# Four attention layers on eight cores: weight splitting moved between engines, all loop orders changed

## The edit

The low parts of all six weight halves of the first pair of layers are made on VectorE (two were before), straight from the unscaled weight. The six scalings of the second pair move from VectorE to ScalarE. The weight loads are issued in another order and, in part, other slots. The bias of the exponentials is the constant `LOG_W` in place of a tile filled by GpSimd. The loops of all engines have a new order, over slots -12 to 21 in place of -10 to 20; the weighted sums of MHA, for one, are taken in slot m + 4 for all banks, where they were in m + 3 (banks 0 and 1) and m + 4 (bank 2). The diff, cut to its core (the loops of ScalarE and GpSimd, and most of the others, are left out):

```diff
-    FIRST_SLOT, LAST_SLOT = -10, 21
+    FIRST_SLOT, LAST_SLOT = -12, 22
...
+    LOG_W = float(np.log(W_P))
...
-    HALVES = [(0, 1), (0, 0), (1, 0), (1, 1), (2, 1), (2, 0), (3, 0), (3, 1), (4, 0), (4, 1), (5, 0), (5, 1)]
-    ACT_SCALED = [(0, 1), (1, 0), (1, 1), (2, 1)]
-    DVE_SCALED = [(3, 0), (3, 1), (4, 0), (4, 1), (5, 0), (5, 1)]
-    DVE_LOW = [(0, 0), (2, 0)]
-    POOL_LOW = [(0, 1), (1, 0), (1, 1), (2, 1), (3, 0), (3, 1), (4, 1), (4, 0), (5, 0), (5, 1)]
+    HALVES = [(0, 1), (0, 0), (1, 0), (1, 1), (2, 0), (2, 1), (3, 1), (3, 0), (4, 0), (4, 1), (5, 0), (5, 1)]
+    ACT_SCALED = [(3, 1), (3, 0), (4, 0), (4, 1), (5, 0), (5, 1)]
+    DVE_SCALED = []
+    DVE_LOW = [(0, 0), (0, 1), (1, 0), (1, 1), (2, 0), (2, 1)]
+    POOL_LOW = [(3, 1), (3, 0), (4, 0), (4, 1), (5, 0), (5, 1)]
...
-            pool.memset(log_w[:, :], float(np.log(W_P))).then_inc(sems["consts"], 1)
...
-                act.activation(p_parts[:, h0:h1, HI, 0:S], probs_m[:, h0:h1, :], ACT.Exp, bias=log_w[:, :],
+                act.activation(p_parts[:, h0:h1, HI, 0:S], probs_m[:, h0:h1, :], ACT.Exp, bias=LOG_W,
                                scale=MHA_SCALE).then_inc(sems["pm_hi"], 1)
```

More of the change, by code:

```diff
@@ L120, in slot_uses @@
         uses = []
-        if n == 1:
-            uses += [("mk", 7, 0)]
-        if 0 <= n + 8 < NB:
-            uses += [("ct", n + 8, 0)]
+        if is_item(n):
+            uses += [("sg", n, 0)]
+        if n == -2:
+            uses += [("mk", 4, 0)]
+        if is_item(n):
+            uses += [("vp", n, 0)]
+            uses += [("sg", n, 1)]
+        if n == 1:
+            uses += [("v", 0, 0)]
+        if is_item(n - 5):
+            uses += [("to", n - 5, 1)]
+        if is_item(n):
+            uses += [("sg", n, 2)]
+        if 0 <= n - 3 < ITEMS - 1:
+            uses += [("v", *divmod(one_more_value(n - 3), 2))]
+        if n == -7:
+            uses += [("mk", 1, 0)]
+            uses += [("mk", 2, 0)]
         if is_item(n - 2):
+            uses += [("mq", n - 2, 0)]
             uses += [("mq", n - 2, 1)]
-        if FOUR <= n + 2 < ITEMS:
-            uses += [("mk", (n + 2) // FOUR * NOC + 2 * ((n + 2) % FOUR), 0)]
         if is_item(n - 4):
-            uses += [("om", n - 4, 2)]
-            uses += [("to", n - 4, 0)]
+            uses += [("om", n - 4, 0)]
         if n == 0:
             uses += [("mk", 6, 0)]
+        if is_item(n + 1):
+            uses += [("q", n + 1, 0)]
+        if n == 1:
+            uses += [("v", 0, 1)]
+        if is_item(n - 4):
+            uses += [("om", n - 4, 1)]
+            uses += [("om", n - 4, 2)]
         if is_item(n - 1):
@@ L137, in slot_uses @@
             uses += [("sm", n - 2, k) for k in range(SB)]
+        if 0 <= n - 3 < ITEMS - 1 and (n - 3) % 2:
+            uses += [("v", *divmod(second_value(n - 3), 2))]
+        if is_item(n - 1):
+            uses += [("ot", n - 1, 0)]
+        if n == -7:
+            uses += [("mk", 3, 0)]
+        if FOUR <= n + 3 < ITEMS:
+            uses += [("mk", (n + 3) // FOUR * NOC + 2 * ((n + 3) % FOUR), 0)]
+        if 0 <= n + 11 < NB:
+            uses += [("ct", n + 11, 0)]
         if is_item(n + 2):
@@ L154, in slot_uses @@
[L154 to L162, removed]
+        if NB <= n - 5 < ITEMS:
+            uses += [("ym", n - 5, 0)]
+        if FOUR <= n + 3 < ITEMS:
+            uses += [("mk", (n + 3) // FOUR * NOC + 2 * ((n + 3) % FOUR) + 1, 0)]
@@ L163, in slot_uses @@
+        if 0 <= n - 5 < NB:
+            uses += [("ym", n - 5, 0)]
+        if n == -8:
+            uses += [("mk", 0, 0)]
         if is_item(n - 1):
             uses += [("yg", n - 1, 0)]
[L165 to L173, removed]
@@ L473, in _ @@
[L473 to L484, removed]
@@ new lines, in _ @@
+                if n == 3:
+                    load_biases()
+                if is_item(n - 1):
+                    turn_low_g(n - 1, 0)
+                if n == -3:
+                    load_gqa(sp, 1)
+                if is_item(n - 1):
+                    turn_low_g(n - 1, 1)
+                if n == -3:
+                    load_mha(3)
+                if n == 4:
+                    load_mha(4)
+                if NB <= n - 6 < ITEMS:
+                    store(n - 6)
+                if n == -6:
+                    load_mha(1)
@@ new lines, in _ @@
+                if is_item(n - 3):
+                    turn_m(n - 3, 0)
+                    turn_m(n - 3, 1)
+                if n == -10:
+                    load_streams(0, FIRST, sems["load_first"])
+                if n == -9:
+                    load_mha(0)
+                if is_item(n):
+                    turn_high_g(n)
+                if n == -10:
+                    load_gqa(sp, 0)
+                if n == -9:
+                    load_streams(FIRST, FOUR, sems["load_next"])
+                if n == -6:
+                    load_streams(FOUR, NB, sems["load_rest"])
+                    load_mha(2)
@@ L500, in _ @@
+                if n == 4:
+                    move_values(0)
+                if n == 5:
+                    load_mha(5)
+                if is_item(n - 3):
+                    turn_m(n - 3, 2)
+                if 0 <= n - 3 < ITEMS - 1 and (n - 3) % FOUR:
+                    move_values(one_more_value(n - 3) // 2)
             sp.wait_ge(sems["stored"], 16 * NB)
@@ new lines, in _ @@
+                if n == -7:
+                    bias_rows()
+                if is_item(n - 3):
+                    probs_low_m(n - 3, 0)
+                if is_item(n + 1):
+                    square_low(n + 1)
+                    spread_keys(n + 1)
+                if is_item(n):
+                    inverse_norm(n)
+                if n == 1:
+                    context_parts(1)
+                if n == 11:
+                    split_half(5, 1)
+                if n == 1:
+                    values_low(0)
@@ L685, in _ @@
+                if n == 7:
+                    split_half(4, 0)
+                if n == 5:
+                    split_half(3, 0)
+                if is_item(n - 3):
+                    probs_low_m(n - 3, 1)
+                if n == -11:
+                    load_tokens()
+                if is_item(n + 2):
+                    x_high_g(n + 2)
+                if n == -6:
+                    context_parts(0)
                 if is_item(n):
                     pack_values(n)
-                if n == -1:
-                    context_parts(0)
@@ L733, in _ @@
[L733 to L737, removed]
-                    split_half(5, 0)
-                if is_item(n + 1):
-                    probs_low_g(n + 1, 0)
-                    probs_low_g(n + 1, 1)
+                if is_item(n - 3):
+                    probs_low_m(n - 3, 2)
+                if n == 2:
+                    values_low(1)
+                if is_item(n + 2):
+                    x_low_g(n + 2)
@@ new lines, in _ @@
+                if n == 2:
+                    split_half(3, 1)
+                if n == -11:
+                    value_ones()
+                if is_item(n - 4):
+                    residual_m(n - 4)
+                if n == 8:
+                    split_half(4, 1)
+                if n == 9:
+                    split_half(5, 0)
+                if 0 <= n - 3 < ITEMS - 1:
+                    values_low(one_more_value(n - 3))
+                if is_item(n):
+                    probs_low_g(n, 0)
@@ L742, in _ @@
+                if 0 <= n - 3 < ITEMS - 1 and (n - 3) % 2:
+                    values_low(second_value(n - 3))
         @block.scalar
@@ new lines, in _ @@
+                if is_item(n - 1):
+                    exponential_g(n - 1)
+                if n == 1:
+                    split_keys_values_g(1)
+                if n == -7:
+                    split_half(1, 0)
+                if n == -1:
+                    keys_m(0, 4)
+                if n == 2:
+                    high_values_m(1)
+                if is_item(n - 2):
+                    turned_out_g(n - 2)
+                if n == 3:
+                    scale_half(3, 0)
+                if 0 <= n - 4 < ITEMS - 1 and (n - 4) % 2:
+                    high_values_m(second_value(n - 4))
@@ new lines, in _ @@
+                if n == 6:
+                    scale_half(4, 0)
+                if 0 <= n - 4 < ITEMS - 1 and (n - 4) % 2:
+                    copy_values_m(second_value(n - 4))
+                if FOUR <= n + 2 < ITEMS:
+                    keys_m((n + 2) // FOUR, 2 * ((n + 2) % FOUR))
+                if n == 2:
+                    copy_values_m(1)
+                if is_item(n + 1):
+                    keys_values(n + 1)
+                if is_item(n - 3):
+                    high_exponential_m(n - 3, 0)
@@ new lines, in _ @@
+                if n == 7:
+                    split_half(4, 1)
+                if n == 8:
+                    scale_half(4, 1)
+                if n == -7:
+                    keys_m(0, 0)
+                if FOUR <= n + 2 < ITEMS:
```

(155 more changed lines are left out.)

402 lines of the change are left out of this document (89 added, 313 removed).

## What the kernel has to compute

```python
def gqa(x, cond, wq, wk, wv, wo, norm_w):            # layers 0, 2
    xn = x * rsqrt(mean(x * x, -1) + 1e-5) * norm_w
    q, k, v = heads(xn @ wq), heads(cond @ wk), heads(cond @ wv)
    attn = softmax(q @ k.T * 8 ** -0.5)
    return x + (attn @ v) @ wo

def mha(x, cond, mask_A, mask_B, Wq, Wk, Wv, Wo, bo, tok_A, tok_B):   # layers 1, 3
    q, k, v = heads(x @ Wq), heads(cond @ Wk), heads(cond @ Wv)
    bias[:, tok_A] = -20 * (1 - mask_A); bias[:, tok_B] = -20 * (1 - mask_B)
    attn = softmax(q @ k.T * 64 ** -0.5 + bias)
    return (attn @ v) @ Wo + bo + x
```

## Baseline

| | before |
|---|---|
| time, median of 3 | 275.13 us |
| profiled execution: its own time | 275.19 us |
| span of its slowest core (core 1) | 273.4 us |
| spans of the eight cores | 267.5 to 273.4 us |
| mean granted TensorE clock, core 1 | 0.969 of full speed |
| TensorE busy | 231.4 us (85%) |
| VectorE busy | 230.9 us (84%) |
| ScalarE busy | 221.8 us (81%) |
| GpSimd busy | 215.8 us (79%) |
| the chain that ended last: TensorE, VectorE, GpSimd, DMA | 57%, 11%, 10%, 10% |

### One profiled run, no edit

One profiled execution on the slowest core, in us unless ns is written; L12 is line 12 of the kernel. 1 busy time (PEld: TensorE's weight loads), 2 busy tenths in 40 slices (PEclk: granted clock), 3 DMA queues, 4 the chain that ended last, 5 costly groups with the idle time before them and its releaser, 6 DMA issues.

```text
span 273.4 us, 10741 instructions; the slowest of 8 cores (267.5 to 273.4 us)
## 1 busy us (share of the span) xinstructions
PE 231.4 (85%) x4072; PEld 196.0 (72%) x4072; DVE 230.9 (84%) x598; ACT 221.8 (81%) x450; POOL 215.8 (79%) x310
## 2 busy tenths in 40 slices
PE   1107954688999997999899999999999999899595
PEld 1105743476788976898788888988897988698584
DVE  3821899698999999999799999999999899857752
ACT  2577897397999996999699989998989799859532
POOL 8189779297999998599799997789997869676230
PEclk9999996598999999999999999999999999999989
DMA  4965622736779996969896978999989999997980
GB/s 94 245 168 158 183 48 53 156 113 134 93 139 177 139 177 98 156 116 226 173 148 125 133 139 103 134 130 158 137 139 143 133 137 145 165 140 144 121 165 19
DMA packets 118824, 37.62 MB, mean 138 GB/s; under 512 B 111955, under 2 KB 117185, under 8 KB 118773
## 3 DMA queue, kind: packets, MB, share of 16 engines
q1 hardware_dynamic: 118645, 36.93, 80.7%
q0 software_dynamic: 128, 0.00, 0.0%
HBM read 7.85 MB, written 0.52 MB: 31 GB/s over the span
## 4 chain that ended last, share of the span: by engine, by line
PE 57%; DVE 11%; POOL 10%; DMA 10%; issue 7%; ACT 2%; SPq 2%; POOLq 0%; ACTq 0%; DVEq 0%
PE ring L1381 34%; DMA turned<-p_parts 7%; PE ring L1578 6%; PE ring L1507 6%; PE ring L1562 3%; DMA turned<-in_mask_S_fk_dram 2%; PE ring L1442 2%; PE ring L1457 2%; POOL p_parts L532 2%; POOL wk_m L532 2%; DVE early L1245 1%; DVE max_g L1170 1%; POOL p_parts_g L532 1%; DVE probs_g L1177 1%; DVE wq_r L1034 1%
## 5 line engine op out<-in xcount | busy, mean ns | idle before, releaser
L532 POOL TENSOR_TENSOR p_parts_g<-probs_g,p_parts_g 128x640 f16<-128x640 f32 (+1 forms) x32 | 42.9, 1363 | 13.3 <-ACT probs_g L840 13.3
L532 POOL TENSOR_TENSOR p_parts<-probs_m,p_parts 128x462 f16<-128x462 f32 (+1 forms) x48 | 45.2, 946 | 9.3 <-ACT probs_m L899 9.3
L1381 PE MATMUL ring<-ctx_four,wk_m 128*128 128x308 f16 x192 | 34.0, 316 | 15.0 <-POOL wk_m L532 11.9
L1381 PE MATMUL ring<-wv_m,ctx_four 128*103 128x512 f16 (+1 forms) x144 | 36.8, 393 | 2.6 <-DVE wv_m L1031 2.6
L1381 PEld LDWEIGHTS ring<-ctx_four,wk_m 128*128 128x128 f16 x192 | 18.8, 103 | 21.6 <-issue 12.1
L893 ACT ACTIVATE p_parts<-probs_m,log_w 128x462 f16<-128x462 f32 (+1 forms) x48 | 30.7, 639 | 1.9 <-DMA turned<-p_parts 1.7
L899 ACT ACTIVATE probs_m<-probs_m,log_w 128x462 f32<-128x462 f32 (+1 forms) x48 | 30.2, 630 | 0.0
L1381 PEld LDWEIGHTS ring<-wv_m,ctx_four 128*103 128x103 f16 (+1 forms) x144 | 18.2, 131 | 13.0 <-issue 4.0
L1214 DVE TENSOR_REDUCE max_m<-ring 128x6 f32<-128x462 f32 (+1 forms) x48 | 26.4, 578 | 0.8 <-PE ring L1507 0.7
L532 POOL TENSOR_TENSOR v_tile<-v_copy,v_tile 103x512 f16<-103x512 f32 (+1 forms) x24 | 27.0, 1127 | 0.0
L1381 PEld LDWEIGHTS ring<-v_tile,turned 77*128 77x128 f16 x576 | 21.1, 98 | 7.7 <-issue 4.8
(11 more groups left out here) (157 smaller groups left out, 660.0 us busy)
## 6 DMA issues: line engine op xcount, KB each, us to landing
st_m<-in_L_xattn_Wk_dram SPq DMA_DIRECT2D x4, 512.0 KB, 6.1
st_m<-in_L_xattn_Wv_dram SPq DMA_DIRECT2D x4, 512.0 KB, 5.6
st_m<-in_L_xattn_Wq_dram SPq DMA_DIRECT2D x2, 512.0 KB, 7.1
st_m<-in_L_xattn_Wo_dram SPq DMA_DIRECT2D x2, 512.0 KB, 9.3
v_fourth<-v_tile SPq DMA_DIRECT2D x8, 105.6 KB
p_tg<-p_parts_g SPq DMA_TRANSPOSE x48, 3.3
turned<-p_parts SPq DMA_TRANSPOSE x48, 4.6
out_dram<-x_nat SPq DMA_DIRECT2D x8, 64.0 KB, 3.0
```

The lines of the kernel that those rows point to most:

```text
L532: return pool.tensor_tensor(out, in_, hi, ALU.subtract)
L1381: ins = pe.matmul(out, a(x), b(y), start=(i == 0), stop=(i == len(passes) - 1))
```

## Timing with the edit

Run time went up by 1.7%.

The kernel after takes 280.9 us where the kernel before takes 275.2 us (medians of 4 runs each); the ratio is 1.0166, with a 95% interval of 1.0108 to 1.0223.

A forecast was written before the change was run, and what follows sets the result against it. The prediction took TensorE as the limit from 80 to 240 us, with only its idle time to win. It summed 275.1 - 2.5 - 3 - 1 + 1.5 + 1 = 271.1 us, range 266.8 to 275.8 us.

The forecast's parts named there:

- The start, -2.5 us: Before 80 us: VectorE makes Wk's low part without GpSimd's wait, TensorE starts 4 us sooner, of which 2.5 us are kept.
- TensorE bounds the steady part, only its idle time can be won: From 80 to 240 us TensorE works 155.0 of 160 us; its work is untouched, leaving 5.0 us idle to win.
- Should remove 3 us of that: Steady part: scores and weighted sums about 6 us further apart cut TensorE's 4.5 us wait for turned probabilities by 3 us.
- VectorE's six scalings less, -1 us: Steady part: VectorE, the next fullest engine, loses six scalings, for about 1 us more gain.
- ScalarE's six scalings, +1.5 us: ScalarE takes six scalings of 1.06 us in a load leaving it 8.5% idle, for 1.5 us lost.
- the strongest rival: ScalarE limits slots taking a scaling, cancels the start's gain, longer drain: about 277.5 us; slower by over 0.2% given 0.20.
- The drain, +1 us: At the end: the pipeline is a slot deeper, so its drain may cost 1 us.

## Review

### Why the prediction was wrong

The forecast was 271.1 us (266.8 to 275.8) and faster; measured were 280.9 us against 275.2, a ratio of 1.0166, slower. The main cause is that transposes on SyncE's queue feed TensorE, and the new order puts 2 MB of weight loads ahead of them, in slots 4 and 5, where the old order had these loads in slots 1 and 6. With the loads and without them, the part from the scores of item 2 to those of item 12 took 141.2 and 135.1 us in the new order, and 137.8 and 135.9 us in the old one; in the time the loads cost 5.6 us (uncertain by 2.0) in the new order and 3.1 us (by 1.7) in the old one. The rest is lost behind item 12, and uses up what the start had won. There TensorE stands idle longer (2.2 us in place of 1.4 between 200 and 245 us) and its clock drops; with the loads cut and the late transposes shortened the new order took 264.5 us in place of 274.5, and no core dropped between 107 and 245 us.

- **The start, -2.5 us: right, a little small.** The low part of Wk left GpSimd's queue, the wait of 11.9 us for it vanished, TensorE took up the first key products at 16.4 to 17.5 us in place of 21.5 to 22.7, and the scores of the first item end at 56.2 us in place of 59.8.
- **TensorE bounds the steady part, only its idle time can be won: right, but it was read as if idle time were only to be taken away.** The sum held no term for new idle time, and none for clock.
- **"Should remove 3 us of that", a wait of 4.5 us for turned probabilities in the steady part, by scores and weighted sums half a slot further apart: this is the step that failed.** Its size was off: the 4.5 us were a sum over the whole span, of which 2.2 us lay between 80 and 240 us on that core (median of the cores 1.8) and 2.3 us in the drain. The distance did grow, from 16 to 21 us for the first of the three banks of heads and from 17 to 22 us for the second (medians, items 5 to 11), and the direct wait fell from 1.8 to 0.4 us there. Yet with the loads cut in both orders, items 2 to 12 took 135.1 us, and 137.1 in a second kernel alike up to its drain, against 135.9: a gain near nothing, and not 3 us. And with the loads in place this part became 3.4 us longer. The distance from scores to weighted sums is only one of two on which a transpose acts. The other is how soon it frees its source buffer: ScalarE waits for it before it writes the next probabilities, and everything behind in ScalarE's order waits too. With the loads of Wv, Wq and Wo ahead of the transposes that wait reached 3.8 us, TensorE stood for 2.6 to 3.5 us, and it then ran at clock 0.50, its level of 1.2 GHz, for 6.8 to 10.2 us on every core. By the Trainium skill, "TensorE: Matmul & The Clock Gate", section "Part 1: The HAM clock gate", the array runs at 1.2 GHz when it has been idle and at 2.4 GHz when busy; the rows agree, with 0.50 behind each of these gaps. The two loads hide each other: with the first moved to slot 1, item 3 came 6 us earlier and the second load took it all back at item 4 (21.9 us for one item), and the time did not fall.
- **VectorE's six scalings less, -1 us: no sign of it.** Outside the stalls, both orders take 12.8 to 14.1 us for an item from item 5 to item 12, and TensorE is busy nearly all of it (49.6 of 50 us between 150 and 200 us in before).
- **ScalarE's six scalings, +1.5 us, and the strongest rival (ScalarE becomes the limit, 277.5 us): the direction of the time was the rival's, its mechanism was not.** Without the scalings the kernel was not faster (ratio 1.0293, against 1.0166). The prediction counted six new scalings (6.3 us) and left out that ScalarE gives up the four of the first pair (4.2 us). It also had no term for the constant bias: the 96 MHA exponentials lost 57 to 92 ns each and the 32 of GQA 63 ns, 10 us together, and ScalarE's busy time fell from 221.8 to 208.9 us. It cost nothing to leave that out: the constant alone in the kernel before gave a ratio of 1.0033 (0.9986 to 1.0080).
- **The drain, +1 us: mis-sized.** Behind the last scores after takes 20.4 us where before takes 18.7 (medians of the cores), and items 13 and 14 cost 2.5 us more, for which the sum had no term. With the late transposes shortened (and the loads cut) both went: items 13 and 14 took 21.5 us, where before takes 22.5, and the drain 16.8. At the end before takes only 9.5 to 11.8 us for an item, while the transposes stay as long. In the old order TensorE has 1.4 us of idle time between 200 and 245 us and no core drops there. After has 2.2 us, six of eight cores drop, and the two cores without a late drop take 12.1 and 12.3 us for item 14 where the others take 14.0 to 16.4.

Two attempts at the end by order alone failed: the last bank of MHA probabilities turned earlier only moved the wait to the next transpose, and an output product moved forward in the drain gave 0.8 us there and nothing in the time. Which part of the new order makes the late idle time longer was not found. Whether the loads hold the transposes back by their place in the queue or by their traffic was not told apart either; with half the bytes of the first load, item 3 ended at 92.3 us, between the 90.3 us with this load away and the 96.3 us with all of it. Why a gap on one core is followed by a drop and a like one on another is not stays open too: before had gaps of 0.6 to 1.0 us near 233 us and no drop; in after, gaps of 0.7 to 1.7 us near 238 us were followed by one on some cores, one of 0.8 us was not, and one core dropped without a gap of that size. What the late transposes cost the kernel before is open as well. The changes in the start were not run alone; their 3.6 us are read from the traces of both kernels. The scores of item 0 ended between 55.9 and 56.7 us in every kernel made from after and between 59.8 and 60.4 us in every one made from before.

### What to carry to other kernels

Before large loads are moved in a queue that also carries transposes, find the slot in which the queue has least to do, and follow not only who reads the transposed data but who waits to overwrite its source, and what stands behind that wait in the engine's order. Before a wait summed over the whole span is put into the steady part, look where in time it lies. Where TensorE bounds a kernel, price every new gap at the gap and at the half clock that can follow it. When taking one suspected cause away changes nothing, look at whether its neighbour took its place before the theory is given up: milestones per item show this where the total does not.

### What the runs showed of the hardware

- A pair of transposes of the MHA probabilities with a 1 MB load just ahead of it in the queue took 6.3 to 8.4 us to issue on the eight cores; with that load cut to a sliver the same pair took 3.4 to 4.7 us. (Another pair took 5.5 us without a load just ahead, at 87.2 us in the kernel with the first load moved.) A single transpose behind the loads of Wq and Wo took 2.9 to 4.3 us, and 1.2 to 2.2 us with both loads cut. With the first load moved one took 4.05 us to issue on core 5, and its data was waited for until 105.1 us, 9.65 us after the start of its issue.
- Replacing the 128x1 bias of an ACTIVATE by a constant saved 92 to 95 ns (683 to 591 and 588 ns for 128x462). The Trainium skill, "ScalarE: Activation LUTs", section "What ACT_TABLE_LOAD costs", gives about 93 ns for each such operand, and the trace agrees. Where the scale stays an operand as well (128x1232), the constant alone in the kernel before saved 91 ns (1410 to 1319 ns), which agrees too; in after, with everything else changed, the same exponential took 1347 ns.
- In after, the gaps of 2.6 to 3.5 us near 88 us were followed by clock 0.50 on all eight cores, for 6.8 to 10.2 us. Items 3 and 4 together took 33.8 us, and 27.6 us in the kernel with both loads cut: 6.2 us lost, about twice the gap.
